# A two-layer graph network: the row gathers are given an explicit index bound

**Profiler page.** The page is one execution under the profiler, slowest core; times in us unless marked ns, Lnnn a source line. Parts: engine busy times, 40 slices in busy tenths (PEclk is TensorE's granted clock), DMA queues, the critical chain, the costliest instruction groups (busy, mean ns, idle before and its releaser), DMA issues.

```text
span 8061.2 us, 180559 instructions
## 1 busy us (share of the span) xinstructions
PE 6776.7 (84%) x52954; PEld 5244.7 (65%) x52954; DVE 4074.6 (51%) x13463; ACT 2012.6 (25%) x4976; POOL 5950.8 (74%) x6300
## 2 busy tenths in 40 slices
PE   5999999999999999999967777777777777787877
PEld 4766666667666666666656666666666666566666
DVE  5444444444444444444455555555555555555555
ACT  5333333333333333333330000000000000000000
POOL 4777777777777777777757777777777777777775
PEclk7999999999999999999989899889988998988898
DMA  6333333333333333333322222222222222222222
GB/s 131 85 82 83 84 82 83 83 82 83 83 82 84 83 82 84 82 82 84 81 80 53 53 53 53 53 53 53 53 53 53 53 53 53 53 53 53 53 53 74
DMA packets 627942, 566.94 MB, mean 70 GB/s; under 512 B 312595, under 2 KB 502171, under 8 KB 627420
## 3 DMA queue, kind: packets, MB, share of 16 engines
q0 software_dynamic: 200192, 256.65, 15.8%
q1 hardware_dynamic: 427724, 309.99, 13.7%
HBM read 544.42 MB, written 21.68 MB: 70 GB/s over the span
## 4 chain that ended last, share of the span: by engine, by line
POOL 36%; PE 28%; issue 26%; DMA 7%; DVE 1%; POOLq 1%; ACT 1%; SPq 0%; DVEq 0%; ACTq 0%
POOL shared L519 31%; PE bank L1088 18%; DMA rows_place<-h_tab,idx 7%; POOL rows_place L519 6%; PE bank L1101 4%; PE bank L1090 3%; PE bank L1103 1%; ACT h_place L562 1%; PE bank L1002 0%; POOLq L348 0%; POOLq L514 0%; DMA qr_tab<-late 0%; PE bank L1021 0%; PE bank L966 0%; DVE stats L692 0%
## 5 line engine op out<-in xcount | busy, mean ns | idle before, releaser
L519 POOL DMA_INDIRECT shared<-p_tab,idx x3128 | 2955.6, 945 | 994.4 <-issue 957.9
L519 POOL DMA_INDIRECT rows_place<-h_tab,idx x3128 | 2951.5, 944 | 975.2 <-issue 853.9
L1088 PE MATMUL bank<-shared,rows_place 128*128 128x256 f32 x6256 | 1817.0, 441 | 880.9 <-issue 764.8
L1088 PEld LDWEIGHTS bank<-shared,rows_place 128*128 128x128 f32 x6256 | 1282.7, 216 | 1143.0 <-issue 800.3
L908 DVE SCALAR_TENSOR_TENSOR shared<-bank,key,late 128x256 f32<-128x256 f32 x3128 | 1295.7, 477 | 866.0 <-PE bank L1090 690.6
L671 ACT ACTIVATE h_place<-bank 128x256 f32<-128x256 f32 x782 | 299.6, 383 | 3564.8 <-PE bank L1090 2889.8
L1002 PE MATMUL bank<-h_sb,w_tile 128*128 128x128 f32 x6256 | 908.4, 288 | 69.6 <-DVE h_sb L825 0.9
L1002 PEld LDWEIGHTS bank<-h_sb,w_tile 128*128 128x128 f32 x6256 | 759.0, 191 | 279.7 <-DVE h_sb L825 279.4
L825 DVE TENSOR_SCALAR h_sb<-bank,be_col 128x128 f32<-128x128 f32 x782 | 274.5, 351 | 1235.0 <-PE bank L995 1235.0
L1021 PE MATMUL bank<-wn_half,h_sb 128*128 128x128 f32 x6256 | 890.7, 285 | 0.0
L1101 PE MATMUL bank<-h_place,w_rel_sb 128*128 128x64 f32 x6256 | 853.5, 294 | 0.0
(11 more groups left out here) (96 smaller groups left out, 5015.8 us busy)
## 6 DMA issues: line engine op xcount, KB each, us to landing
rows_place<-in_dst_c SPq DMA_DIRECT2D x782, 192.0 KB
shared<-in_edge_cols SPq DMA_DIRECT2D x782, 128.0 KB
shared<-p_tab,idx POOLq DMA_INDIRECT x3128
rows_place<-h_tab,idx POOLq DMA_INDIRECT x3128
qr_w<-qr_tab SPq DMA_DIRECT2D x782, 18.0 KB
qr_tab<-late SPq DMA_DIRECT2D x21, 336.0 KB, 5.8
res<-in_x SPq DMA_DIRECT2D x14, 448.0 KB, 6.9
idx<-in_src_t SPq DMA_DIRECT2D x392, 8.0 KB
```

Of the source, the lines that this page charges most:

```text
L519: pool.indirect_dma_start(out=rows_of[s][:, t, :], out_offset=None, in_=table, in_offset=bass.IndirectOffsetOnAxis(ap=idx[k][:, s * TC + t ...
L1088: pe.matmul(bank[s][:, 0:RW], rows[s][:, t, :], hot_rel[s % 2][:, t, :], start=(t == 0), stop=(t == TC - 1))
```

**Starting point.**

- median of 3 runs: 8055.26 us (8055.08 to 8057.45)
- profiled execution: 8063.03 us
- span of its profile: 8061.2 us
- PE busy: 6776.7 us (84%)
- POOL busy: 5950.8 us (74%)
- DVE busy: 4074.6 us (51%)
- ACT busy: 2012.6 us (25%)
- granted TensorE clock, mean: 0.941

**Computes.**

```python
h = relu(layernorm(x))
edge_in = concat([h[src], h[dst], edge_attr_64])
msg = relu(relu(edge_in @ We1 + be1) @ We2 + be2)
node_msg = relu(relu(concat([h[dst], msg]) @ Wn1 + bn1) @ Wn2 + bn2)
x = x + h + segment_sum(node_msg, dst)              # layer 0

h = relu(layernorm(x))
H = einsum('ni,rio->rno', h, W)                     # 8 relations
x = x + relu(segment_sum((H[etype, src] + b[etype]) * weight, dst))   # layer 1
```

**Patch.** Each gather now also names a bound for its row numbers, the last row of the table (`NPAD - 1`), and asks that a number beyond it be skipped without an error. As no row number lies beyond the table, the same rows are fetched into the same places. One call makes the gathers of both layers.

```diff
                     pool.indirect_dma_start(
                         out=rows_of[s][:, t, :], out_offset=None, in_=table,
                         in_offset=bass.IndirectOffsetOnAxis(ap=idx[k][:, s * TC + t:s * TC + t + 1], axis=0),
+                        bounds_check=NPAD - 1, oob_is_err=False,
                     ).then_inc(landed[s], 16)
```

**Estimate beforehand.** The prediction took POOL's gathers to bound both layers; 8055 us plus 0 for the register load plus 0 for the comparison gave about 8,056 us, with a range of 8,040 to 8,700 us.

**Effect.** The edit cost 4.0% of the run time.

The kernel with the bound takes 8383.56 us (median; 8382.06 to 8387.56), the kernel before 8058.54 us (8055.08 to 8061.15) beside it: ratio 1.0405, 95% interval 1.0393 to 1.0416. That is 325 us slower. The profiled execution's span grew from 8061.2 to 8380.8 us, by 319.6 us.

What follows compares the result with a forecast made beforehand.

Steps and rivals of the forecast that it cites:

- POOL sets the pace: Both layers: a gather starts every 1.25 us, so 6,256 gathers make 7,820 of the 8,055 us.
- each nanosecond on every gather costs 6.3 us: Both layers' gathers: nothing else has to move, so each nanosecond put on every gather moves the kernel's end by 6.3 us.
- a gap of 0.30 us before each gather: POOL's idle time ahead of a gather, the same between chunks as between gathers of one chunk.
- the register load costs nothing: POOL's sequencer: loading the bound into a register adds 0 us, as the sequencer runs ahead of the gather.
- The 20 ns that the prediction put on an exposed load: POOL's sequencer: a register load exposed by 20 ns would give 125 us, 8,180 us in all.
- the comparison costs 0 ns: Inside each gather: comparing 128 numbers with the bound adds 0 ns; taken as likeliest, narrowly.
- The likeliest case: The program writing the transfers always compares, with a bound merely never met before, so the change adds 0 ns.
- no change: Whole kernel: time within 0.2% of the kernel before, chance 0.45.
- The way to the slower side: Each gather: the bounded one takes a longer path, 94 ns more, 590 us, ending about 8,645 us; slower had chance 0.43.
- an estimated tenth more work per row number: Inside each gather: 0.74 ns on 7.4 ns per row number (944 / 128), 94 ns on each gather.

**Why the prediction was right and where it was wrong.**

**The main cause, outright.** A gather with an explicit bound keeps POOL busy some 53 ns longer, 997 ns against 944 ns at 128 row numbers, and POOL sets the pace of both layers. The 6,256 gathers grew by 329.0 us of busy time in all, 52.6 ns each, and the kernel by 325 us. With the bound kept and its register set only once the kernel still took 8384.96 us, with all gathers at 997 ns, so the register moves have no part in it. With the bound in layer 0 alone it took 8221.08 us, half of the loss.

**That POOL sets the pace, and each nanosecond on every gather costs 6.3 us: right.** The prediction read this from a gap of 0.30 us before each gather that was the same at the edge of a chunk as inside one. 329.0 us of busy time became 325 us of kernel time. Each layer's stretch of gathers grew by 164 us, and TensorE's wait for the rows of layer 0 by 168.0 us. That TensorE was busier in sum before the change, 84% against 74%, did not make it the one to wait for. The Trainium skill (Perfetto Trace Analysis, DMA Instruction — SWDGE (GPSIMD)) says that the end of such an instruction in a profile is the moment when its last descriptor is written, not when the data has moved; the trace agrees, since single gathers of 128 rows without a bound, run behind all other work, landed 2.3 us after their start (median) with a busy time of 0.94 us. By that section of the Trainium skill it is the writing of the transfer that filled POOL and that the bound made longer; no run looked inside a gather.

**That the register load costs nothing: right for this kernel.** The load is there, 6,256 moves of 29 ns, and the idle time before the gathers is unchanged, 1968.9 us against 1969.6 us. The reason given held as well: the sequencer runs ahead of the engine. The kernel's last move stands at 8328.6 us and its last gather starts at 8342.8 us, with ten other gathers started between them. Where it can't run ahead, the load is dear: with gathers that each waited for the one before to land, 0.75 us passed from the landing to the next gather with the load, and 0.26 us with the register set once. The 20 ns that the prediction put on an exposed load was far too small for that case; in the kernel's loops nothing of it was exposed.

**That the comparison costs 0 ns, and so about 8,056 us: wrong.** This is the step that failed. The likeliest case supposed that a gather without a bound compares all the same. The two do not take the same time: it is 944 against 997 ns inside the loops, and 944 against 996 ns with nothing else on the core. Whether the extra time is a comparison or something else in the gather is open. The prediction said that no row could show this price, and gave "no change" a chance of 0.45 against 0.43 for slower, a narrow lead on no evidence; what the rows did show was that any price at all would be multiplied by 6,256.

**The way to the slower side: right that the gather itself takes longer, wrong in the price and in what it is counted by.** It supposed an estimated tenth more work per row number, 94 ns a gather, 590 us, 8,645 us in the end. Measured: 52.6 ns, 325 us, 8384 us. And the price does not go by the row number. It was 38 ns with 16 row numbers, 40 with 32, 38 with 64, 40 with 96 and 52 with 128. The duration of the gather itself divides badly by its rows too: 839 ns with 16 row numbers and 942 with 128, so 944 / 128 = 7.4 ns, from which the prediction worked out its tenth, was never the price of one; the slope between these is (942 - 839) / 112 = 0.9 ns. The Trainium skill (DMA: Bandwidth & Descriptors, Anatomy of one DMA — SWDGE (gpsimd) path) says that one can emit a lot of descriptors before their added cost shows; the slope of 0.9 ns a row agrees. For a kernel of short gathers it is the fixed part that fills the engine, by an estimate from these two sizes 839 - 16 x 0.9 = 825 ns of the 942. The range, 8,040 to 8,700 us, held the time because it was stretched to take in the slower case; none of the prediction's sums led to 8,384 us, so that it fell inside is owed to the width.

**The few microseconds left.** Outside the two stretches of gathers the profiled span shrank by 8.9 us, 6.5 of them behind the last gather. There TensorE's last two projections took 3.61 and 3.60 us before, at a granted clock of 0.50 (8024 to 8034 us; that is 1.2 GHz, the lower of its two levels), and 1.93 and 1.93 us after, at 1.00, or 2.4 GHz (8348 to 8354 us). All 150 matmuls behind the last gather took 27.59 and 20.76 us. This is one execution of each kernel.

**What to carry to other kernels.**

Where one engine does the same short instruction thousands of times back to back, price a change by that instruction: 53 ns were 4% of a kernel of 8 ms, and a bound that no row number reaches is not free. If a bound is wanted, larger gathers pay for it less often: per row number it cost 38 / 16 = 2.4 ns in a gather of 16 and 52 / 128 = 0.4 ns in one of 128; no run tried other sizes in the loops. Set its register once, outside the loop. In the loops here, where the sequencer ran ahead, that gained nothing, but with gathers that each waited for the one before to land it saved 0.5 us a gather.

**What the runs showed of the hardware that was not expected.**

- A gather's length hardly follows its rows: medians of 839, 864, 902, 912 and 942 or 944 ns for 16, 32, 64, 96 and 128 row numbers of 128 bytes each. Rows four times as long (`h_tab`) made no difference, 944 ns both.
- The bound's price is steady at 38 to 40 ns up to 96 row numbers and 52 to 54 ns at 128. Why it steps up at the end is open. What the fixed part consists of is open too.
- A bound that reports an error instead of skipping costs 12 ns more, 1008 against 996 ns, with no number out of bounds.
- One register move between a wait and a gather delayed the gather by 0.5 us though it is 29 ns long, while 6,256 of them in the loops delayed nothing. There POOL's sequencer was some ten gathers ahead of the engine: 1,349 moves of layer 1 against 1,339 gathers started by 6016.7 us.
- TensorE's granted clock was lower in layer 1 where the gathers were slower. These are the stretches of layer 1, first of the kernel before and then of the kernel after (us, then busy us and instructions of PE, PEld, DVE, ACT and POOL, then granted clock, DMA share, GB/s):

```profile
4111.00:8018.00 3907.00, 3049.16 (x19498) 2422.94 (x19498) 2244.06 (x8989) 350.75 (x1562) 2951.47 (x3128) 0.90 0.21 53
```

```profile
4273.00:8344.00 4071.00, 3251.62 (x19498) 2557.45 (x19498) 2246.44 (x8989) 352.31 (x1562) 3116.40 (x3128) 0.84 0.20 51
```

  The same 19,498 matmuls, spread over 4% more time, were granted a mean of 0.84 instead of 0.90 of full speed (means of stretches at both levels, 1.2 and 2.4 GHz) and took 202 us more. It cost nothing, since POOL set the pace: the stretch grew by what the gathers did. With the bound in layer 0 alone, layer 1's clock was back at 0.90, and with the register set once and all gathers at 997 ns it was 0.84 again. In layer 0 it was 0.99 with the bound and without. Why it falls in layer 1 alone is open.
